# Mark rows and their axis on all 128 partitions in a graph network kernel

**Profiler page.** How to read it: one execution, slowest core, us unless ns; L and a number is a source line. 1 busy time by engine, 2 the same in 40 slices (tenths; PEclk the granted TensorE clock), 3 DMA queues, 4 the chain that set the end, 5 groups by cost and what they waited for, 6 DMA issues and landing times. The chain is left out here.

```text
span 9386.1 us, 187631 instructions
## 1 busy us (share of the span) xinstructions
PE 7540.5 (80%) x46504; PEld 5202.2 (55%) x46505; DVE 5511.0 (59%) x17878; ACT 3411.6 (36%) x7766; POOL 1445.1 (15%) x1976
## 2 busy tenths in 40 slices
PE   1554542777668999999995997999899999999996
PEld 0433331444544444324774995888766665666664
DVE  6555554555325555563114445666699998777775
ACT  2100000444404555203770002343322224788884
POOL 0777774000002222100000000000000000000000
PEclk9999999555665555557997995555599999999997
DMA  1000001000201111001333000000000000000000
GB/s 62 3 3 3 3 3 36 3 3 3 84 2 46 53 54 53 24 5 48 92 89 84 2 2 21 0 0 0 0 0 0 0 0 0 0 0 0 0 0 4
DMA packets 147280, 183.71 MB, mean 20 GB/s; under 512 B 40165, under 2 KB 140893, under 8 KB 145403
## 3 DMA queue, kind: packets, MB, share of 16 engines
q1 hardware_dynamic: 119638, 173.93, 6.2%
q0 software_dynamic: 27520, 8.06, 1.3%
HBM read 100.36 MB, written 80.60 MB: 19 GB/s over the span
## 5 line engine op out<-in xcount | busy, mean ns | idle before, releaser
L501 POOL DMA_INDIRECT slots<-place_stage,place_stage_i x825 | 983.8, 1192 | 359.9 <-issue 357.3
L1830 DVE TENSOR_REDUCE gat_max_group_top<-gat_max_ps_m 125x1 f32<-125x512 f32 x1504 | 960.9, 688 | 1.6 <-PE gat_max_ps_m L1788 1.6
L1788 PE MATMUL gat_max_ps_m<-gat_rows_rows,g_ident_b 94*125 94x512 bf16 x3008 | 897.1, 379 | 0.0
L1893 PE MATMUL gat_sum_ps_y<-gat_sum_y,gat_sum_oh 128*125 128x260 f32 x3016 | 786.5, 405 | 76.9 <-DVE gat_sum_y L1957 64.0
L1665 PEld LDWEIGHTS gat_score_ps_a<-gat_attr_attr,gat_score_oh 128*125 128x125 f32 x3016 | 723.8, 331 | 138.0 <-issue 103.0
L1957 DVE TENSOR_TENSOR gat_sum_y<-gat_sum_ps_x,gat_sum_y 128x256 f32<-128x256 f32 x1504 | 566.2, 418 | 210.1 <-ACT gat_sum_y L1934 209.6
L1260 DVE TENSOR_REDUCE gat_score_z<-gat_score_ps_x 128x264 f32<-128x792 f32 x376 | 369.6, 983 | 489.7 <-PE gat_score_ps_x L1217 489.7
L1893 PEld LDWEIGHTS gat_sum_ps_y<-gat_sum_y,gat_sum_oh 128*125 128x125 f32 x3016 | 550.1, 192 | 192.6 <-DVE gat_sum_y L1957 106.3
L1621 ACT ACTIVATE gat_score_wide<-gat_score_ps_row 125x512 bf16<-125x512 f32 x758 | 411.3, 594 | 630.9 <-PE gat_score_ps_row L1611 630.3
L1665 PE MATMUL gat_score_ps_a<-gat_attr_attr,gat_score_oh 128*125 x3016 | 633.0, 333 | 0.0
L779 DVE TENSOR_TENSOR first_counts<-first_counts,build_blk 125x125 f32 x1504 | 430.8, 286 | 340.3 <-PE build_blk L747 136.4
(11 more groups left out here) (430 smaller groups left out, 14500.1 us busy)
## 6 DMA issues: line engine op xcount, KB each, us to landing
stash<-gat_score_z SPq DMA_DIRECT2D x376, 132.0 KB, 1.7
gat_sum_z<-stash SPq DMA_DIRECT2D x376, 132.0 KB, 2.1
countsd<-first_counts SPq DMA_DIRECT2D x1, 17089.8 KB
second_counts<-countsd SPq DMA_DIRECT2D x1, 17089.8 KB
slots<-place_stage,place_stage_i POOLq DMA_INDIRECT x825, 2.6
load_recs<-slots SPq DMA_DIRECT2D x2, 4512.0 KB, 14.8
sort_attrs<-in_edge_attr_dram SPq DMA_DIRECT2D x1, 6445.3 KB
slots<-decode_empty POOLq DMA_DIRECT2D x1, 4512.0 KB, 71.7
```

Of the source, the lines that this page charges most:

```text
L501: pool.indirect_dma_start(out=rows, out_offset=bass.IndirectOffsetOnAxis(stage_i[:, half, t:t + 1], 0), in_=stage[:, half, t, :], in_offse ...
L1788: mm = pe.matmul(bank[:, :].rearrange("p (u e) -> p u e", u=GRP), one, rows[:, k * GRP:(k + 1) * GRP, h, part, :], start=False, stop=(part ...
L1830: v.tensor_reduce(group_top[b][:, h:h + 1], ps_m[(k * H + h) % 4][:, :], AX_X, ALU.max).then_inc(reduced, 1)
L1893: mm = pe.matmul(ps_y[b][:, 0:M], oh[b][:, t, 0:LO], y[b][:, t, :], start=(t == 0), stop=(t == GRP - 1))
```

**Timings so far.**

- median of 3 runs: 9385.84 us (9382.46 to 9389.43)
- profiled execution: 9387.89 us
- its span: 9386.1 us
- mean granted TensorE clock: 0.78
- TensorE matmul busy: 7540.5 us (80%)
- VectorE busy: 5511.0 us (59%)
- ScalarE busy: 3411.6 us (36%)
- GpSimd busy: 1445.1 us (15%)

**Computes.**

```python
h = relu(_layernorm(x)); x = x + _L0_gnn_ref(h, edge_index, ...)              # 3 x: segment_sum(x[src], dst)/deg @ Wl + x @ Wr + b
h = relu(_layernorm(x)); x = x + _L1_gnn_ref(h, edge_index, edge_attr_8, ...)
#   pre = xl[src] + xr[dst]; scores = leaky(pre) @ att; smax = segment_max(scores, dst)
#   ex = exp(scores - smax[dst]); out = segment_sum(ex / denom[dst] * xl[src], dst)
h = relu(_layernorm(x)); x = x + _L2_gnn_ref(h, W, b, src, dst)               # 10 x: segment_sum((h*norm_src)[src], dst)
h = relu(_layernorm(x)); x = x + _L3_gnn_ref(h, edge_index, edge_attr_16, ...) # as L1, four heads
```

**Modification.** The tiles of the mark rows and of the axis get 128 partitions in place of 8 (KM). The loads still write the first 6 rows of marks and the first 8 of the axis; the memset of ones covers all 128 mark rows, and a new GpSimd memset fills the axis with zeros before its 8 rows are loaded. The matmuls take the whole tiles, so that they contract over 128 rows.

```diff
@@ build_marks
+        axis_clear = st.sem("axis_clear")
...
+            @block.gpsimd
+            def _(pool):
+                pool.memset(g.axis[:, :, :, :], 0.0).then_inc(axis_clear, 1)
+
...
                 sp.wait_ge(axis_out, 16)
-                sp.dma_start(g.axis[:, :, :, :], g.axis_dram).then_inc(out, 16)
+                sp.wait_ge(axis_clear, 1)
+                sp.dma_start(g.axis[0:KM, :, :, :], g.axis_dram).then_inc(out, 16)
@@ class Marks
-        self.rows = [st.sb(f"marks{h}", [KM, SPAN], BF16) for h in range(2)]
+        self.rows = [st.sb(f"marks{h}", [P, SPAN], BF16) for h in range(2)]
@@ program
-        g.axis = st.sb("axis", [KM, 2, 2, LO], BF16)
+        g.axis = st.sb("axis", [P, 2, 2, LO], BF16)
```

**Outcome.** Change in run time: -3.7%.

The kernel after takes 9037.14 us (median of 4 runs, 9031.68 to 9041.45), the kernel before in the same session 9384.78 us: a ratio of 0.9629, with a 95% interval of 0.9612 to 0.9645. That is 348 us less, where 535 us were forecast. The profiled execution's span went from 9386.1 to 9029.9 us (356.2 us less), the mean granted clock from 0.78 to 0.843.

The account below looks back on a forecast made before the run. The prediction took TensorE's clock of 0.50 to hold back three mark stages; gains of 350 us (scores), 135 (maxima) and 50 (count blocks) sum to 535 us, so about 8850 us, range 8730 to 9060 us.

Parts of the forecast that it names:

- That the change can act only through TensorE's clock: All five kinds of changed matmul: no loop instruction added, columns unchanged, so any gain must come from the clock; 535 us forecast.
- That rows and not busy time alone set the clock: Maxima, PE busy 457.62 of 460 us at 0.50: more rows should lift the clock; a clock ignoring zero-weighted rows got 8%.
- Scores at 1.70 us a group: First attention's scores: 371 groups fall from 2.64 to 1.70 us each, loop turns included, gaining 350 us.
- the turn of the loop: Scores: allowance for loop turns, taking a group from 1.50 us to 1.70 us.
- the 1.50 read right after the run-up: Scores: two groups lay 1.50 us apart just after the run-up, at clock 1.00; basis for 1.70 us a group.
- Maxima at 0.87 us a group: First attention's maxima: 373 groups of 1.23 us fall to about 0.87, where DVE would bind, gaining 135 us.
- the forecast's way: Maxima: added rows lift TensorE's clock from 0.50 until DVE binds at about 0.87 us a group, gaining 135 us.
- Count blocks, where VectorE was said to wait 136.4 us for TensorE: Count blocks: 136.4 us of DVE waiting for PE is the most that can go; clock rise about even, 50 us counted.
- The weighted sum at a clock near 1.00, so nothing: Last mark stage: it already runs near clock 1.00, so a gain of nothing was forecast.

**Why the forecast had the right direction and 187 us too much.**

The changed matmuls stand in four stages: the count blocks, and the first attention layer's scores, maxima and weighted sum, each over 376 groups of edges.

The main cause of the measured 348 us is TensorE: matmuls over 128 rows in place of 8 lifted its clock in the scores, and they let the weights of the neighbouring matmul be loaded ahead. Runs with 64, 65, 96 and 128 rows divide the scores' 258.7 us. From 8 to 64 rows the scores lost 51 us, and the loads of the mark matmuls still waited (115.2 us in all with 8 rows, 96.8 with 64); from 65 to 128 they lost 116 us, and these loads showed no such wait at either end: 167 us with no change in whether the loads wait, as the clock went from 0.50 to 0.63 and from 0.76 to 0.94. From 64 to 65 they lost 92 us; there the loads stopped waiting and the clock rose from 0.63 to 0.76, and how much is whose was not parted. The 77 us of the maxima and the 14 us of the weighted sum could be had from the weight loads alone: 65 rows brought both in full, the maxima at a clock of 0.53, and the sum ran at 1.00 before and after.

- That the change can act only through TensorE's clock, since a matmul's time goes by its columns: this step failed, as it left out the weight loads. In the maxima, where matmuls of 8 and of 128 rows took turns, each started 0.62 us after the one ahead at a clock of 0.50; with 128 rows in both it was 0.43 us at the same clock. The sign of it stood in the profile before: every second weight load of the maxima began 0.44 us after the load ahead of it had ended, when the matmul between them was done (161.6 us in all under "issue"). The Trainium skill, "TensorE: Matmul & The Clock Gate" (section "Step-by-step: what each phase is for"), says that the next tile's weights load while this tile's matmul runs, where row groups don't conflict or the background buffer takes them. The trace agrees for heights of 65, 96, 97 and 128 rows beside 128, and not for 8 or 64 rows beside 128.
- That rows and not busy time alone set the clock, because a fully busy maxima stage stood at 0.50: this held. With 65, 96 and 128 rows, where no load waited any more, the maxima took the same 382 us at clocks of 0.53, 0.69 and 0.92; with zeros in the added rows it was 0.89. The Trainium skill, in the same page (section "What's actually happening"), has the clock set by how busy the PE has been recently; in the kernel before TensorE came out of the run-up of the maxima (the matmuls ahead of the stage) at 1.00, matmul behind matmul, and the clock fell to 0.50 all the same. But in the scores rows weren't the only brake: there TensorE loads 20 block numbers into registers once in four groups, and with 8 rows and these loads made once ahead of the loop the clock was 1.00.
- Scores at 1.70 us a group, of which 0.2 us was for the turn of the loop: they take 1.94 (730.9 us for 376 groups). Between the register loads a group takes 1.3 us, better than the 1.50 read right after the run-up. The term that was mis-sized is the turn of the loop, which costs 0.6 us a group: at each register load the next group comes some 2 us late. With the numbers loaded once ahead of the loop the scores took 506.0 us, and the clock, which had kept falling back to a mean of 0.94, was 1.00. At the slow clock most of this stop had been hidden under matmuls still to run: TensorE idled 62.3 us in the scores before and 190.8 us after. With the loads made once, 8 rows gave 535.8 us, also at 1.00; so 30 us of what the rows brought there don't come from the clock.
- Maxima at 0.87 us a group, bound by VectorE: VectorE does bind, and a group takes 0.79 us between stops, but once in four groups VectorE loads its own block numbers, about 1.1 us, and the mean is 1.02. Without these loads the stage took 296.9 us in place of 381.8. The clock, which the forecast made the cause, was worth nothing once the loads ran ahead: 381.9 us at 0.69, 381.7 at 0.53. But the forecast's way would have done as much: with 64 rows, while the loads still waited, the first 18 us of the stage stood at 1.00, and a group took 1.02 us there too (16 groups in 16.4 us). Either was enough.
- Count blocks, where VectorE was said to wait 136.4 us for TensorE and the clock might give back 50: no gain, and the reading of the row was wrong. The idle time is VectorE's own load of 16 numbers, and TensorE is named though it was itself waiting: the block matmuls waited 232.3 us for VectorE in the kernel after. The row was 136.4 us before and after. With 8 rows, a clock of 0.50 and the numbers loaded once, the stage fell from 804.6 to 624.5 us; with 128 rows and 0.77 on top, to 614.3.
- The weighted sum at a clock near 1.00, so nothing: it lost 14 us, since weight loads that wait cost there too.

That the total came this near is in part luck: the gain of the maxima came with weight loads that the forecast had not counted, and the 14 us of the weighted sum made up for a part of the missing count blocks.

**What to carry to other kernels.**

Beside a busy TensorE at half clock read two things: how many rows its matmuls span, and whether matmuls of different heights alternate, with weight loads that wait ("issue") behind each one. Padding the shallow ones with rows that multiply to zero mended both here, with 65 rows and more; with 64 the loads still waited and the weighted sum grew by 37 us. Before pricing a faster engine, look for work that its slowness hides: register loads once in several groups became the largest remaining stop in three stages, worth 500 us in this kernel after the change (9037.14 to 8536.66 us), though with block numbers that don't change. Taken out of the kernel with 8 rows they were worth 632 us, more than the 348 of the rows: 454 us in the scores, whose clock rose with it to 1.00, and 180 in the count blocks; both changes together gave 848 us. And an idle time put down to another engine that had finished, or was itself waiting, is likely the engine's own.

**What the runs showed of the hardware that was not expected.**

- One row decided: with 64 rows beside matmuls of 128 the weight loads waited, with 65 they did not (448.6 against 381.7 us in the maxima). From 65 to 96 and 128 rows the maxima and the sum changed no more.
- A height in between can be worse than a small one: the weighted sum took 578.9 us with 8 rows, 616.3 with 64 and 565.1 with 65, all at a clock of 1.00. That stage also has a matmul of 3 rows ahead of the marks and matmuls of 128 rows behind them. The first mark started 0.23 us after the 3-row matmul with 8 rows, 0.31 or 0.32 us with 64, 65 and 128; from the first mark to the first 128-row matmul it was 0.32 us with 8 rows, 0.33 with 64 and 0.24 with 65 or 128. With 64 rows both steps are long.
- More rows don't give the clock a level of its own: within the scores after, whole stretches stand at 1.00 (2867 to 2878 us) and others at 0.50 (2879 to 2881 us), and the means of 0.63 to 0.94 are shares of time at the two levels, 1.2 and 2.4 GHz.
- After the run-up of the maxima in the kernel before, the clock was 1.00 for some microseconds of marks and then fell, with TensorE never idle by its records:

```profile
3868.00:3872.00 4.00, 4.00 (x12) 1.43 (x11) 3.03 (x8) 0.00 (x0) 0.00 (x0) 1.00 0.02 6
3874.00:3880.00 6.00, 6.00 (x10) 1.68 (x10) 4.39 (x13) 0.00 (x0) 0.00 (x0) 0.50 0.01 4
```
